# TensorE's attention order from a written table, with PSUM divided anew

## The diff under test

The maxima now use four banks, two sets of two chunks each, so every reduction covers two chunks. The scores have three banks, one for each matmul, and each exponential covers 512 columns in place of 1024. The weights p are four buffers, and values are weighed tile by tile, one or two tiles behind the scores. TensorE's order in a job is a written string for each of the two sizes: S is one score matmul, V one weighing, A one group of two chunks, M the transposed maximum of the next job, O the transposed output of the previous one. All projected blocks are made before the first job, with the values and the first groups of chunks between them; the first head's keys and queries are loaded from two queues. VectorE's code keeps its form, with the new list of groups.

```diff
+TURNS = {13: "ASSVASSAVSSAVASSAVSSAVASSVASVSSAVASSVASSVASSOVSMASSAVSSAV",
+         16: "SSAVSASSVSAVSSAVSSAVSSAVSSAVSSAVSSASVASVSSASVSAVSSOVSSMASAVSVASSVA"}
+BEHIND = {13: 2, 16: 1}
...
+    def group(kind, job, at, n):
+        side = len(groups) % 2
+        count["incs"] += n
+        order.append(("group", len(groups), 0))
+        groups.append(Group(kind, job, at, n, 2 * side, count["order"], count["incs"], held[side]))
+        held[side] = count["order"]
+        count["order"] += 1
+
+    def chunks():
         job, at = divmod(count["chunk"], CHUNKS)
...
+        group("chunk", job, at, 2)
+        count["chunk"] += 2
+
+    owed, of_all, left = 0.0, sum(cost for _, cost in pieces) / (CHUNKS + AHEAD), list(pieces)
+    while count["chunk"] < CHUNKS + AHEAD:
+        chunks()
+        if count["chunk"] == CHUNKS + 6:
+            group("max", 0, 0, 1)
+        while left and of_all * count["chunk"] >= owed + left[0][1]:
+            owed += left[0][1]
+            order.append(("piece", left.pop(0)[0], 0))
+    order += [("piece", at, 0) for at, _ in left]
...
+        for turn in TURNS[NT]:
+            if turn == "S":
+                order.append(("score", *divmod(scored, 2 * NT)))
+                scored += 1
+            elif turn == "V":
+                if weighed >= 0:
+                    order.append(("weigh", *divmod(weighed, NT)))
+                weighed += 1
+            elif turn == "M":
+                if j + 1 < JOBS:
+                    group("max", j + 1, 0, 1)
+            elif turn == "O":
+                if j:
+                    group("out", j - 1, 0, 1)
+            elif count["chunk"] < total:
+                chunks()
...
-                ("p", [P, 2, 2, 2, BANK], F32), ("late", [P, 2, BANK], F32), ("mx", [P, 2, CHUNKS], F32), ("nm", [P, 2, CH], F32),
+                ("p", [P, PB, 2, BANK], F32), ("mx", [P, 2, CHUNKS], F32), ("nm", [P, 2, CH], F32),
...
-               [("s", [P, 2, 2, BANK], F32), ("ring", [P, 3, BANK], F32), ("acc", [P, BANK], F32)]) as (s, b, block):
+               [("s", [P, 3, BANK], F32), ("ring", [P, 4, BANK], F32), ("acc", [P, BANK], F32)]) as (s, b, block):
...
+            def score(j, at):
+                h, half, unit = j // 2, j % 2, j * 2 * NT + at
+                kt, u = divmod(at, 2)
+                rows, o = tiles[kt][1], TILE2 * u
+                if at == 0:
+                    pe.wait_ge(s.m_in, 32 * (j + 1))
+                if unit >= 3:
+                    pe.wait_ge(s.probs, unit - 2)
+                nc.tensor.matmul(b.s[0:rows, unit % 3, :], b.k[o:o + ROWS, h % 2, kt * P:kt * P + rows],
+                                 b.q[o:o + ROWS, h % 2, half * BANK:(half + 1) * BANK], start=True, stop=True).then_inc(s.scores, 1)
+
+            def weigh(j, kt):
+                h, rows = j // 2, tiles[kt][1]
+                pe.wait_ge(s.probs, 2 * (j * NT + kt + 1))
...
+                for i in range(4):
+                    mm = nc.tensor.matmul(b.acc[32 * i:32 * i + 2 * DH, 0:2 * P], b.v[0:rows, h % 2, kt, :],
+                                          b.p[0:rows, (j * NT + kt) % PB, i // 2, i % 2 * 2 * P:(i % 2 + 1) * 2 * P],
+                                          start=(kt == 0), stop=(kt == NT - 1))
                 mm.then_inc(s.pv, 1)
...
+            def exponential(j, at):
+                kt, u = divmod(at, 2)
+                unit, tile_at, rows = j * 2 * NT + at, j * NT + kt, tiles[kt][1]
+                act.wait_ge(s.scores, unit + 1)
+                if tile_at >= PB:
+                    act.wait_ge(s.pv, tile_at - PB + 1)
+                nc.scalar.activation(b.p[0:rows, tile_at % PB, u, :], b.s[0:rows, unit % 3, :],
+                                     ACT.Exp, scale=b.alpha[0:rows, 2:3]).then_inc(s.probs, 1)
+
+            for at in range(EARLY):
+                evacuate(at)
+            load_first(act, TILE2)
...
             act.wait_ge(s.lo_early, EARLY)
...
+            act.wait_ge(s.lo, 2 * HALF - EARLY)
+            for what, i, kt in order:
+                if what == "score":
+                    exponential(i, kt)
+                elif what == "weigh" and kt == NT - 1:
+                    copy_acc(i)
```

More of the change, by code:

```diff
@@ L349, in _ @@
                 mm.then_inc(s.turned, 1)
-Group = namedtuple("Group", "kind job at count bank order incs after after_act")
-def plan(NT, JOBS, CHUNKS, late, first_piece, leading):
-    AHEAD = 16
[L361 to L386, removed]
-        job, at = divmod(count["chunk"], CHUNKS)
[L388 to L419, removed]
-    for j in range(JOBS):
[L421 to L443, removed]
@@ new lines, with plan @@
+Group = namedtuple("Group", "kind job at count bank order incs after")
+TURNS = {13: "ASSVASSAVSSAVASSAVSSAVASSVASVSSAVASSVASSVASSOVSMASSAVSSAV",
+         16: "SSAVSASSVSAVSSAVSSAVSSAVSSAVSSAVSSASVASVSSASVSAVSSOVSSMASAVSVASSVA"}
+BEHIND = {13: 2, 16: 1}
+def plan(NT, JOBS, CHUNKS, pieces):
+    AHEAD = 16
+    total = JOBS * CHUNKS
+    groups, order = [], []
+    count = {"order": 0, "incs": 0, "chunk": 0}
+    held = [None, None]
+    def group(kind, job, at, n):
[6 more added lines that the diff above has]
+    def chunks():
+        job, at = divmod(count["chunk"], CHUNKS)
+        group("chunk", job, at, 2)
[9 more added lines that the diff above has]
+    order += [("piece", at, 0) for at, _ in left]
+    scored, weighed, normed = 0, -BEHIND[NT], 0
+    for j in range(JOBS):
+        for turn in TURNS[NT]:
[14 more added lines that the diff above has]
+                chunks()
+    order += [("weigh", *divmod(i, NT)) for i in range(weighed, JOBS * NT)]
+    group("out", JOBS - 1, 0, 1)
+    return groups, order
@@ L451, in attention @@
     NT = len(tiles)
-    PAIRS = -(-NT // 2)
     JOBS = 2 * NH
@@ L466, in attention @@
     EARLY = HALF - 2
[L467 to L471, removed]
+    pieces = ([("block", i) for i in range(EARLY + 4)] + [("value", t) for t in range(NT)]
+              + [("block", i) for i in range(EARLY + 4, 2 * HALF)])
+    FIRST = EARLY + 4
+    mixed = list(range(FIRST, FIRST + 4)) + [at for pair in zip(range(FIRST + 4, len(pieces) - 6), range(len(pieces) - 6, len(pieces))) for at in pair]
+    mixed += [at for at in range(FIRST, len(pieces)) if at not in mixed]
+    pieces = pieces[:FIRST] + [pieces[at] for at in mixed]
+    PB = 4
+    groups, order = plan(NT, JOBS, CHUNKS, [(at, 2 if pieces[at][0] == "block" else 1) for at in range(FIRST, len(pieces))])
     last_chunk = {gr.job: gr.order for gr in groups if gr.kind == "chunk"}
@@ L487, in attention, with piece_bank @@
         LOAD = 6 * 16
-        wabs = b.p[:, 0, :, :, :].rearrange("p a b c -> p (a b c)").rearrange("p (j k d) -> p j k d", j=2 * KC, k=KC)[:, 0:2]
+        wabs = b.p[:, 0, :, :].rearrange("p a b -> p (a b)").rearrange("p (j k d) -> p j k d", j=2, k=KC)
         def full(i):
-            if i >= HALF:
-                return b.late[:, i % 2, 0:blocks[i][3]]
-            return b.p[:, 1 - i // 4 % 2, i % 4 // 2, i % 2, 0:blocks[i][3]]
+            at = (i + 4) % (2 * PB)
+            return b.p[:, at // 2, at % 2, 0:blocks[i][3]]
+        def piece_bank(at):
+            if at < 7:
+                return b.s[:, at, :] if at < 3 else b.ring[:, at - 3, :]
+            return b.s[:, (at - 7) % 3, :]
         def half_of(i, which):
@@ L498, in half_of, with load_keys @@
             return part[:, m, j, which, c0:c0 + cs]
-        def load_keys(sp, h):
+        def load_keys(eng, h, o):
             of = slice(h % 8 * DH, (h % 8 + 1) * DH)
[L502 to L505, removed]
@@ L507, in load_queries @@
-        def load_queries(sp, h, half):
+            eng.dma_start(b.k[o:o + DH, h % 2, 0:n], part[of, h // 8, 0, 0, 0:n]).then_inc(k_in[h % 2], 16)
+            eng.dma_start(b.k[o + DH:o + 2 * DH, h % 2, 0:n], part[of, h // 8, 0, 0, 0:n]).then_inc(k_in[h % 2], 16)
+            eng.dma_start(b.k[o + LOWROWS:o + MROWS, h % 2, 0:n], part[of, h // 8, 0, 1, 0:n]).then_inc(k_in[h % 2], 16)
+        def load_queries(eng, h, half, o):
             of = slice(h % 8 * DH, (h % 8 + 1) * DH)
             to = slice(half * BANK, (half + 1) * BANK)
[L510 to L513, removed]
+            c0 = half * QROWS + (BANK if o else 0)
+            eng.dma_start(b.q[o:o + DH, h % 2, to], part[of, h // 8, 1, 0, c0:c0 + BANK]).then_inc(q_in[h % 2][half], 16)
+            eng.dma_start(b.q[o + DH:o + 2 * DH, h % 2, to], part[of, h // 8, 1, 1, c0:c0 + BANK]).then_inc(q_in[h % 2][half], 16)
+            eng.dma_start(b.q[o + LOWROWS:o + MROWS, h % 2, to], part[of, h // 8, 1, 0, c0:c0 + BANK]).then_inc(q_in[h % 2][half], 16)
@@ L515, in max_rows, with load_first @@
+        def load_first(eng, o):
+            eng.wait_ge(s.q_rows, 2)
+            eng.wait_ge(s.k_rows, 4)
+            eng.wait_ge(s.hi_early, HALF // 2)
+            eng.wait_ge(s.lo_early, HALF // 2)
+            load_keys(eng, 0, o)
+            eng.wait_ge(s.hi_early, EARLY)
+            eng.wait_ge(s.lo_early, EARLY)
```

(140 more changed lines are left out.)

## The computation

```python
q = (xq @ Wq + bq).reshape(B, Lq, nh, dh)
kv = (xkv @ Wkv + bkv).reshape(B, Lkv, 2, nh, dh)
scores = jnp.einsum('bqhd,bkhd->bhqk', q, k) / jnp.sqrt(jnp.float32(dh))
attn = jax.nn.softmax(scores, axis=-1)
out = jnp.einsum('bhqk,bkhd->bqhd', attn, v).reshape(B, Lq, H)
```

## Where the time went without the edit

| what | value |
|---|---|
| median of 3 runs | 4695.54 us (4691.14 to 4696.68) |
| the profiled execution's own time | 4690.98 us, span 4689.2 us |
| TensorE matmuls busy | 4043.5 us (86%) |
| VectorE busy | 3338.0 us (71%) |
| ScalarE busy | 2769.3 us (59%) |
| GpSimd busy | 156.5 us (3%) |
| mean granted TensorE clock | 0.959 of full speed |

### One profiled run, no edit

One profiled execution on the slowest core, in us unless ns is written; L12 is line 12 of the kernel. 1 busy time (PEld: TensorE's weight loads), 2 busy tenths in 40 slices (PEclk: granted clock), 3 DMA queues, 4 the chain that ended last, 5 costly groups with the idle time before them and its releaser, 6 DMA issues. The chain is left out here.

```text
span 4689.2 us, 80714 instructions
## 1 busy us (share of the span) xinstructions
PE 4043.5 (86%) x32618; PEld 1705.8 (36%) x32618; DVE 3338.0 (71%) x5510; ACT 2769.3 (59%) x2997; POOL 156.5 (3%) x230
## 2 busy tenths in 40 slices
PE   5888888999998988887888888989888878888889
PEld 3322225545563322224332224633222233322236
DVE  5888884432047899995788886178999967888870
ACT  2777773211114788884577775147888855777751
POOL 1000000000000000000000000010000000000000
PEclk8999999999998999999999999989999998999999
DMA  2000000001000000000000001000000000000000
GB/s 60 10 14 14 15 14 21 17 16 37 0 7 19 12 17 17 16 13 15 14 13 16 14 15 34 7 15 17 17 14 14 17 11 15 14 15 14 14 25 18
DMA packets 87643, 78.37 MB, mean 17 GB/s; under 512 B 42514, under 2 KB 75747, under 8 KB 87272
## 3 DMA queue, kind: packets, MB, share of 16 engines
q1 hardware_dynamic: 87272, 73.21, 6.6%
HBM read 27.29 MB, written 2.10 MB: 6 GB/s over the span
## 5 line engine op out<-in xcount | busy, mean ns | idle before, releaser
L863 DVE TENSOR_REDUCE L2sat_mx<-L2sat_ring 128x2 f32<-128x1024 f32 (+1 forms) x672 | 621.9, 965 | 65.4 <-PE L2sat_ring L639 54.5
L863 DVE TENSOR_REDUCE L3sat_mx<-L3sat_ring 128x2 f32<-128x1024 f32 (+1 forms) x672 | 621.9, 965 | 65.4 <-PE L3sat_ring L639 54.5
L769 ACT ACTIVATE L3sat_p<-L3sat_s,L3sat_alpha 128x1024 f32<-128x1024 f32 x512 | 543.5, 1113 | 116.7 <-PE L3sat_s L661 114.8
L769 ACT ACTIVATE L2sat_p<-L2sat_s,L2sat_alpha 128x1024 f32<-128x1024 f32 x512 | 543.5, 1113 | 116.7 <-PE L2sat_s L661 114.8
L863 DVE TENSOR_REDUCE L0at_mx<-L0at_ring 128x2 f32<-128x802 f32 (+1 forms) x672 | 508.4, 789 | 103.1 <-PE L0at_ring L639 101.6
L863 DVE TENSOR_REDUCE L2cat_mx<-L2cat_ring 128x2 f32<-128x802 f32 (+1 forms) x672 | 508.0, 789 | 98.9 <-PE L2cat_ring L639 97.6
L863 DVE TENSOR_REDUCE L3cat_mx<-L3cat_ring 128x2 f32<-128x802 f32 (+1 forms) x672 | 508.1, 789 | 98.1 <-PE L3cat_ring L639 96.8
L769 ACT ACTIVATE L3cat_p<-L3cat_s,L3cat_alpha 128x1024 f32<-128x1024 f32 (+1 forms) x416 | 447.4, 1112 | 154.1 <-PE L3cat_s L661 154.1
L769 ACT ACTIVATE L2cat_p<-L2cat_s,L2cat_alpha 128x1024 f32<-128x1024 f32 (+1 forms) x416 | 447.3, 1112 | 153.9 <-PE L2cat_s L661 153.8
L769 ACT ACTIVATE L0at_p<-L0at_s,L0at_alpha 128x1024 f32<-128x1024 f32 (+1 forms) x416 | 447.3, 1112 | 153.5 <-PE L0at_s L661 153.3
L639 PE MATMUL L3sat_ring<-L3sat_k,L3sat_q 49*128 49x512 f16 x1024 | 258.6, 391 | 85.6 <-DVE L3sat_mx L863 74.2
(11 more groups left out here) (519 smaller groups left out, 5014.3 us busy)
## 6 DMA issues: line engine op xcount, KB each, us to landing
L2sat_k<-L2s_part SPq DMA_DIRECT2D x96, 64.0 KB, 2.4
L3sat_k<-L3s_part SPq DMA_DIRECT2D x96, 64.0 KB, 2.3
L0at_k<-L_part SPq DMA_DIRECT2D x96, 50.0 KB, 2.2
L2cat_k<-L2c_part SPq DMA_DIRECT2D x96, 50.0 KB, 2.2
L3cat_k<-L3c_part SPq DMA_DIRECT2D x96, 50.0 KB, 2.2
L_w<-in_L_xcond_e_w SPq DMA_DIRECT2D x3, 1536.0 KB, 11.2
L0at_q<-L_part SPq DMA_DIRECT2D x192, 16.0 KB, 1.8
L2sat_q<-L2s_part SPq DMA_DIRECT2D x192, 16.0 KB, 1.8
```

The source lines that it names most:

```text
L769: nc.scalar.activation(b.p[0:rows, pair % 2, kt % 2, :, :], b.s[0:rows, unit % 2, :, :], ACT.Exp, scale=b.alpha[0:rows, 2:3]).then_inc(s.p ...
L863: nc.vector.tensor_reduce(b.mx[:, gr.job % 2, gr.at:gr.at + gr.count], b.ring[:, gr.bank:gr.bank + gr.count, 0:WIDE], AX.X, ALU.max).then_ ...
```

## A guess before measuring

The prediction took ScalarE as the bound after the change. Cross jobs at -115 us, self jobs at +13 us and early blocks about even gave 4595 us, with a range of 4500 to 4690.

## Timing with the edit

The kernel now needs 6.1% less time.

The changed kernel takes 4401.56 us (median of 4, 4399.22 to 4418.16) against 4693.34 us before (median of 4, 4686.52 to 4696.68). The ratio is 0.9388, with a 95% interval of 0.9362 to 0.9413: 292 us faster. The forecast of 4595 us had the direction, but its range of 4500 to 4690 us ended 98 us above the measured time.

The account below looks back on a forecast made before the run.

Parts of the forecast that it names:

- waits between the engines were what could be won: Attention jobs before: no engine full, VectorE busy 94% of self and 83 to 85% of cross windows, the rest hand-over waits.
- 1.5 us of waits in a cross job and 0.5 us in a self job: Attention jobs after: waits assumed to remain beyond ScalarE's work, giving 18.4 us a cross job and 21.2 a self job.
- ScalarE becomes the bound: Attention jobs after: doubled exponential count brings ScalarE to 20.7 us a self job and 16.9 a cross job, above VectorE.
- 0.635: ScalarE in attention jobs: assumed us for each 512-column exponential in a row, against 687 ns measured singly.
- The sum: All attention jobs: 96 cross jobs save 115 us, 64 self jobs add 13 us, giving 4595 us.
- the copy of the accumulator, put at 0.38 us: ScalarE in each attention job: fixed 0.38 us added to the exponentials' time.
- The waits left over: Attention jobs after: waits forecast to stay beside ScalarE's work, 0.5 us a self job and 1.5 a cross job.
- the sign for self-attention: Self-attention jobs: forecast slower, 21.2 us against 21.0, 64 x +0.2 = +13 us.
- the early blocks are about even: Stage lead and first jobs: blocks moved ahead lengthen the lead and free the first jobs, about even.
- TensorE's changes between scores and weighings might cost the gain: Rival, attention jobs: twice the changes at 0.2 us each, plus ScalarE's single banks, give 4755 us; chance of slower 0.18.

## Afterwards

### Why the prediction had the direction and missed the size

**The main cause.** The kernel became 292 us faster because TensorE, which takes its matmuls in the written order, no longer stands still before a full bank of the row maxima while ScalarE waits for the scores behind it: in 300 us of self-attention it had no matmul running in 34.1 us before, 33.1 us of it in waits for the maxima, and in 0.3 us after. It takes two steps together, the fourth bank for the maxima and the written order. With one PSUM bank moved back from the maxima to the scores, everything else of the change kept, the kernel took 4746.73 us in place of 4401.56. With the new PSUM but the weighings in pairs, as the old rule places them, it took 4771.56. Each step undone costs more than the whole gain, and with both undone (three banks for each of the two, weighings in pairs) it took 5128.99 us. The steps need each other, as far as these times show, because the maxima's fourth bank is taken from the scores: with weighings in pairs four scores come before the next pair, and with three banks the fourth waited 0.84 us for ScalarE, while under the written order a fourth score bank is worth only 20 us.

**That waits between the engines were what could be won: right.** The prediction read from the windows that no engine was full before, 94% for VectorE in self-attention and about 84% in cross-attention. The trace shows TensorE's loads waiting 97.3 of 300 us for VectorE's maxima before, and 4.7 after. But the prediction did not ask which wait the fourth bank takes away, and simply left 1.5 us of waits in a cross job and 0.5 us in a self job. Neither figure was worked out from a wait, so that they come near is in part luck. Measured, with ScalarE's busy time per job (511.5 and 617.3 us over 32) taken off the job: 17.1 - 16.0 = 1.1 us in a cross job, 19.9 - 19.3 = 0.6 us in a self job.

**That ScalarE becomes the bound: right, with a term too large.** Over the 32 self jobs TensorE's matmuls are busy 99% and ScalarE 97% of the time, so both are close; that ScalarE sets the pace is read from the waits, in which TensorE's loads waited 91.9 and 68.5 of 300 us for ScalarE and ScalarE 8.7 us for scores. In self-attention the timeline of the kernel after repeats every 19.90 us, and ScalarE idles 0.58 us of it:

```profile
1667.40 0.40 ACT L719 ACTIVATE L2sat_o_t<-L2sat_acc 128x256 f32<-128x256 f32 x1
1667.67 10.59 ACT L727 ACTIVATE L2sat_p<-L2sat_s,L2sat_alpha 128x512 f32<-128x512 f32 x18
1678.42 6.17 ACT L727 ACTIVATE L2sat_p<-L2sat_s,L2sat_alpha 128x512 f32<-128x512 f32 x10 [0.16 <-PE L2sat_s L641]
1685.01 2.42 ACT L727 ACTIVATE L2sat_p<-L2sat_s,L2sat_alpha 128x512 f32<-128x512 f32 x4 [0.42 <-PE L2sat_s L641]
1687.30 0.40 ACT L719 ACTIVATE L2sat_o_t<-L2sat_acc 128x256 f32<-128x256 f32 x1
```

Eighteen exponentials of 687 ns take 10.59 us, so each costs (10.59 - 0.69) / 17 = 0.58 us in a row; over the stage it is 613.1 / 1024 = 0.60. The prediction took 0.635, from 687 ns less 52. The 52 ns was the busy time over the count of the 1024-column exponentials against their mean, an average over a row that waits had cut into pieces. The trace of before had the better number:

```profile
1661.20 2.12 ACT L769 ACTIVATE L2sat_p<-L2sat_s,L2sat_alpha 128x1024 f32<-128x1024 f32 x2 [0.77 <-PE L2sat_s L661]
```

Two of 1113 ns take 2.12 us, an overlap of 0.11 us, twice what was taken. The Trainium skill, "ScalarE: Activation LUTs", section "What ACT_TABLE_LOAD costs", says that back-to-back ACTIVATEs overlap by about 93 ns; the two traces show 105 here, and the measured figure is the one to use.

**The sum.** Forecast against measured, by job: ScalarE's work in a self job 20.7 us against 19.3, in a cross job 16.9 against 16.0. That is 64 x 1.4 + 96 x 0.9 = 176 us of the 193 us missed. Most of it is the exponential (0.60 us over the self-attention stage against 0.635); about 0.25 us a job is the copy of the accumulator, put at 0.38 us, which overlaps its neighbours too. The waits left over, 0.5 against 0.6 and 1.5 against 1.1, are -6 + 38 = 32 us. The parts exceed the miss by 15 us, mainly the places outside the jobs, which became 21 us longer. So the failed step is the price of ScalarE's instructions in a row, above all of a 512-column exponential, and behind it the waits in cross-attention. It turned the sign for self-attention: the forecast had its 64 jobs 13 us slower, and they became 95 us faster; the cross jobs, forecast at 115 us faster, became 215 us faster.

**That the early blocks are about even: right, as far as durations show.** No run puts them back alone. The first jobs no longer carry late blocks; before, a self job took 21.4 us over the whole stage and 21.0 in its later part, 64 x 0.4 = 26 us. The lead of a self-attention stage grew from 69.4 to 74.0 us; five leads of that size would be 23 us.

**That TensorE's changes between scores and weighings might cost the gain: did not come about, but they are real.** After a weighing the next weight load starts 0.41 us after the end of the last one. TensorE's weighings cover 328.0 us of L2sat in place of 275.2; with 512 weighings in place of 256 that is 0.21 us for each one more, and the prediction had put 0.2. The Trainium skill, "TensorEngine Tiling (Array Packing)", section "Key Properties", says that a change of tiling mode drains TensorE; the gap agrees with that. TensorE's busy time in the 32 jobs of a self-attention stage rose from 607.0 to 632.5 us, of 637.0, but this lies in time that it had spent waiting. With the weighings in pairs the kernel has half of those changes and takes 370 us more: TensorE is away from the scores for 1.07 us at a time, and then waits for a free one of the three score banks.

**What stays open.** The fourth bank of the maxima does two things: groups are of equal length, so that TensorE can fill one while VectorE reads the other, and 160 reductions a stage fall away (VectorE's busy time went from 3338.0 to 3215.2 us over the kernel). No run separates them, but the work has a bound. With one bank moved back to the scores VectorE was busy 3378.8 us, 164 us more than in the kernel after, and the kernel took 345 us more; so at least about half of that is waiting. With three banks for the maxima under the written order, VectorE was busy 269 or 270 of 300 us and waited for TensorE besides. The table was written for groups of two; an order written for groups of two and one was not tried. Nor is it shown how much a fourth score bank is worth when only the order changes. It was also not tried to make ScalarE's work smaller in the kernel after; with TensorE and VectorE at 99% and 92% of the self jobs, little should be left there.

### What to carry to other kernels

Where one in-order engine feeds two consumers, the bank that one consumer frees late stalls the other as well. Count banks by which wait comes last: here, starting from three banks each for the maxima and the scores and one accumulator, the eighth was worth 365 us to the maxima and 20 us to the scores. With few banks the order must not keep the feeding engine away from one consumer for long. A division of banks and an order may each pay only with the other, so try them together before giving up on one. Take the price of an instruction in a row from an unbroken row in the timeline, not from busy time over count, when the engine idles often.

### What was not expected of the hardware

- ACTIVATEs in a row overlap by about 0.105 us at either width: 687 ns become 0.58 us, 1113 become 1.01. Halving the width of ScalarE's work thus costs 613.1 against 543.5 us a stage, 13%, where the means alone (1.37 against 1.11 us for 1024 columns) say 23%.
- Per column, VectorE's reduction of PSUM costs the same at either width, and what fewer instructions save is a fixed part: 1024 columns in one instruction take 1211 ns, two of 512 take 2 x 678, so 0.145 us is saved for each pair joined. In the kernel before (shortest, median and longest; the shortest is a 512-column one):

```profile
L863 DVE TENSOR_REDUCE L2sat_mx<-L2sat_ring x672: 678/1211/1227, 1423.2 to 2125.3; 128x2 f32<-128x1024 f32 x100, 128x1 f32<-128x512 f32 x68
```

- The granted clock did not fall with a fuller TensorE. It was 0.96 to 0.99 in the job windows before, with TensorE busy 85 to 89%, and 0.97 to 1.00 after, with 94 to 99% (1.00 being the 2.4 GHz level). The clock is not what made the gain: over the whole kernel it was 0.959 before and 0.972 after, and with a bank moved back from the maxima to the scores it was 0.977 in a kernel 345 us slower.
